# Retention: query and key rotated from even and odd projections, with the order of the expert stage's adds and layer norms changed

### Which function is being tuned?

```python
def _xpos(x, downscale=False):            # scale_vec, sin, cos as tables over position and feature pair
    ...
    sin_s = jnp.repeat(sin * scale, 2, axis=-1)
    cos_s = jnp.repeat(cos * scale, 2, axis=-1)
    x1, x2 = x[..., 0::2], x[..., 1::2]
    rot = jnp.stack((-x2, x1), axis=-1).reshape(x.shape)
    return x * cos_s[None] + rot * sin_s[None]

def _L1_attn_ref(X, W_Q, W_K, W_V):       # retention
    Q = _xpos(X @ W_Q)
    K = _xpos(X @ W_K, downscale=True)
    V = X @ W_V
    att = jnp.einsum('bnh,bmh->bnm', Q, K) * D[None]      # D: lower triangle, 0.96875 ** (n - m)
    return att @ V

def _L1_ffn_ref(x, gate_w, gate_b, W1, W2, W3, Ws1, Ws2, Ws3):
    ...                                   # dw: weights of the best 2 of 8 experts for each token
    h = jax.nn.silu(jnp.einsum('td,eid->tei', xt, W1)) * jnp.einsum('td,eid->tei', xt, W3)
    y = jnp.einsum('tei,edi,te->td', h, W2, dw)
    z = jax.nn.silu(xt @ Ws1.T) * (xt @ Ws3.T) @ Ws2.T
    return (y + z).reshape(B, S, D)

x = x + 0.5 * _L1_ffn_ref(_layernorm(x, axis=-1), ...)
x = x + _L1_attn_ref(_layernorm(x, axis=-1), ...)
x = x + 0.5 * _L1_ffn_ref(_layernorm(x, axis=-1), ...)
```

### What does the change do?

The weights of query and key are split into even columns and odd columns when they are rounded, and the swapped copies go. One group is now a query or key for 512 tokens: 12 matmuls for odd and even together, then VectorE makes four products with the tables and one sum, and GpSimd one difference. The low parts of the scores, half of them VectorE's before, are all GpSimd's. The first two of four groups of a sequence stand ahead of the rest: for the first sequence right behind the experts' loop, for the second ahead of the last four products of the first. In the experts, four steps instead of two carry two `down`s, the late ones write to banks 6 and 7, two instead of four `down`s trail, and the statistics, the normalisation and the transposes for the first sequence's retention stand at earlier steps. Its core:

```diff
-        FIRST_DOWN, TWO_DOWNS = 6, (18, 24)
+        FIRST_DOWN, TWO_DOWNS = 6, (18, 22, 26, 28)
...
+        LATE_DOWNS = [downs_after[i][1] for i in TWO_DOWNS]
+        down_bank = [6 if n in LATE_DOWNS else 4 for n in range(NU)]
...
-        RET_QK = [(m, oc, half) for half in range(NHALF) for m in range(2) for oc in range(DC)]
+        RET_QK = [(m, half) for half in range(NHALF) for m in range(2)]
...
 GpSimd
+            def rotation(b, groups):
+                for g in groups:
+                    m, half = RET_QK[g]
...
+                    nc.gpsimd.tensor_tensor(rot[:, g % 2, 0, :], rot[:, g % 2, 0, :], rot[:, g % 2, 1, :], ALU.subtract).then_inc(r_even.sem, 1)
+                    for n, (which, chunk) in enumerate(((2, 1), (0, 0))):
+                        pool.wait_ge(r_qhi.sem, r_qhi.at(b, 2 * g + n + 1))
+                        nc.gpsimd.tensor_tensor(rq_lo[:, m, chunk, cols], rot[:, g % 2, which, :], fl(rq_hi[:, m, chunk, cols]),
+                                                ALU.subtract).then_inc(r_qlo.sem, 1)
...
                 for i, (nh, mt, c0) in enumerate(RET_STEPS):
-                    if i % 2:
-                        continue
                     pool.wait_ge(r_athi.sem, r_athi.at(b, i + 1))
+                if b < B - 1:
+                    rotation(b + 1, (0, 1))
...
             experts(0, 3)
+            rotation(0, (0, 1))
 VectorE (DVE)
-                    if m == 0 and i in (NU - 2, NU - 1):
-                        ln_normalise(0, l + 1, i - (NU - 2))
...
+                    if m == 0 and LN_AFTER < i <= LN_AFTER + 4:
+                        k = i - LN_AFTER - 1
+                        ln_normalise(0, l + 1, k // 2, range(2 * (k % 2), 2 * (k % 2) + 2))
...
+            def rotation(b, groups):
+                for g in groups:
+                    m, half = RET_QK[g]
...
+                    nc.vector.tensor_tensor(to[:, 1, :], odd, sine, ALU.mult).then_inc(r_sine_odd.sem, 1)
...
+                    nc.vector.tensor_tensor(odd, odd, cosine, ALU.mult).then_inc(r_cosine_odd.sem, 1)
...
+                    nc.vector.tensor_tensor(to[:, 2, :], even, sine, ALU.mult).then_inc(r_sine_even.sem, 1)
+                    nc.vector.tensor_tensor(to[:, 0, :], even, cosine, ALU.mult).then_inc(r_cosine_even.sem, 1)
...
+                    nc.vector.tensor_tensor(to[:, 2, :], odd, to[:, 2, :], ALU.add).then_inc(r_odd.sem, 1)
...
-                def scores_lo(i):
 TensorE (PE)
+            def rotation(b, groups):
+                for g in groups:
...
+                    if g % 2 == 0:
+                        x_ready(b, 4, half)
+                    if g >= 2:
+                        pe.wait_ge(r_odd.sem, r_odd.at(b, g - 1))
+                    elif b:
+                        pe.wait_ge(r_decayed.sem, r_decayed.at(b - 1, RS - 2 + 2 * g))
+                    for chunk, sig in ((1, r_odd_ready), (0, r_even_ready)):
+                        cols = slice(chunk * P, (chunk + 1) * P)
+                        for c in range(DC):
+                            last = split3(bank[2 * (g % 2) + chunk], r_hi[:, m, c, cols], r_lo[:, m, c, cols],
+                                          x16[:, b, c, half, 0, :], x16[:, b, c, half, 1, :], c == 0, c == DC - 1)
+                        last.then_inc(sig.sem, 1)
...
-                for k in range(4):
-                    if k == 1:
-                        pe.wait_ge(x_added.sem, x_added.before(b, l))
-                    rotated(k)
                 for t in range(TPH):
                     values_of(t)
-                for k in range(4, 8):
-                    rotated(k)
+                rotation(b, (2,))
                 for t in range(TPH, TT):
                     values_of(t)
-                for i in range(TPH + 2):
+                rotation(b, (3,))
+                for i in range(SCORES_FIRST):
                     scores(i)
                 for t in range(TPH):
                     mix(t)
+                for i in range(SCORES_FIRST, SCORES_LN):
+                    scores(i)
...
+                if b < B - 1:
+                    rotation(b + 1, (0, 1))
                 for t in range(TPH, TT):
                     mix(t)
```

More of the change, by code:

```diff
@@ L49, in shape_tables @@
     down = (f(1.0) / scale).astype(f)
-    rows = [np.repeat(x, 2, 1).T.reshape(DC, P, S) for x in
-            (cos * scale, sin * scale, cos * down, sin * down)]
-    xpos = np.stack(rows, 0).transpose(2, 0, 1, 3).astype(f).copy()
+    xpos = np.stack([x.T for x in (cos * scale, sin * scale, cos * down, sin * down)], 1).astype(f).copy()
     diff = np.arange(S)[None, :] - np.arange(P)[:, None]
@@ L219, in build_program @@
     place["at"] = phase0
-    ra_ = sb("ra_", [P, 2, HALF], f32)
-    rb_ = sb("rb_", [P, 2, HALF], f32)
+    rot = sb("rot", [P, 2, 3, HALF], f32)
+    ra_ = sb("ra_", [P, 4, HALF], f32)
     rq_hi = sb("rq_hi", [P, 2, DC, S], f32r)
@@ L524, in build_program @@
         TRAILING = range(at_down, NU)
-        WEIGHTS_AFTER = {0: 2, 6: 3, 13: 4, 15: 5, 17: 6, 20: 7, 24: 8}
+        LATE_DOWNS = [downs_after[i][1] for i in TWO_DOWNS]
+        down_bank = [6 if n in LATE_DOWNS else 4 for n in range(NU)]
+        down_before = [max([k for k in range(n) if down_bank[k] == down_bank[n]], default=None) for n in range(NU)]
+        WEIGHTS_AFTER = {0: 2, 7: 3, 13: 4, 15: 5, 17: 6, 20: 7, 24: 8}
+        LAST_OF_FIRST = down_no[NX - 1, 1]
+        LN_AFTER = next(i for i in range(NU) if LAST_OF_FIRST in downs_after[i])
+        assert LN_AFTER + 4 < NU
         assert sorted(DOWNS) == sorted(UPS)
-        RET_QK = [(m, oc, half) for half in range(NHALF) for m in range(2) for oc in range(DC)]
-        MIX_BANK = [4, 5, 6, 7, 4, 5, 2, 3]
+        RET_QK = [(m, half) for half in range(NHALF) for m in range(2)]
+        N_RET_SPLIT = 5
+        MIX_BANK = [(4, 5, 6, 7, 4, 5, 6, 7), (4, 5, 6, 7, 4, 5, 2, 3)]
+        SCORES_FIRST, SCORES_LN = 6, 8
         RET_STEPS = [(nh, mt, max(0, mt - nh * TPH) * P) for nh in range(NHALF) for mt in range((nh + 1) * TPH)]
@@ L799, in retention @@
                     rsqrt_ln(of_x, l_next, half)
[L800 to L804, removed]
+                rotation(b, (2, 3))
                 for i, (nh, mt, c0) in enumerate(RET_STEPS):
-                    if i % 2:
-                        continue
                     pool.wait_ge(r_athi.sem, r_athi.at(b, i + 1))
-                    nc.gpsimd.tensor_tensor(at_lo[:, mt, c0:], ra_[:, 0, c0:], fl(at_hi[:, mt, c0:]),
-                                            ALU.subtract).then_inc(r_atlo[0].sem, 1)
+                    nc.gpsimd.tensor_tensor(at_lo[:, mt, c0:], ra_[:, i % 4, c0:], fl(at_hi[:, mt, c0:]),
+                                            ALU.subtract).then_inc(r_atlo.sem, 1)
+                if b < B - 1:
+                    rotation(b + 1, (0, 1))
             ffn(0, 0)
@@ L1071, in experts @@
                     silu_hi(i)
-                    if i in (0, 7):
-                        logits_copy(i // 7)
+                    if i in (0, 8):
+                        logits_copy(i // 8)
                     if i == 2:
                         ln_hi(1, l, 0)
-                    if i in (2, 9):
-                        router_exponential(i // 9)
-                    if i == 4:
+                    if i in (2, 10):
+                        router_exponential(i // 10)
+                    if i == 5:
                         ln_hi(1, l, 1)
+                    if m == 0 and i == NU - 2:
+                        ln_hi(0, l + 1, 0)
                     if i in WEIGHTS_AFTER:
@@ L1091, in retention_weights_hi @@
                 act.wait_ge(ret_in.sem, 16 * 3)
[L1092 to L1103, removed]
+                if part == 2:
+                    nc.scalar.activation(r_hi[:, part], r_raw[:, part], copy, scale=l_inv[:, 2:3]).then_inc(r_hi_done.sem, 1)
+                    return
+                raw = r_raw[:, part].rearrange("p c (i two) -> p c i two", two=2)
+                for odd in range(2):
+                    nc.scalar.activation(r_hi[:, part, :, odd * P:(odd + 1) * P], raw[:, :, :, odd], copy,
+                                         scale=l_inv[:, 2:3]).then_inc(r_hi_done.sem, 1)
+            def rotation(b, groups):
+                for g in groups:
+                    m, half = RET_QK[g]
+                    for n, (which, chunk, sig) in enumerate(((2, 1, r_odd), (0, 0, r_even))):
+                        act.wait_ge(sig.sem, sig.at(b, g + 1))
+                        nc.scalar.activation(rq_hi[:, m, chunk, half * HALF:(half + 1) * HALF], rot[:, g % 2, which, :],
+                                             copy).then_inc(r_qhi.sem, 1)
             def retention(b, l):
[L1106 to L1109, removed]
                 def v_hi(t):
@@ L1178, in ln_variance, with ln_normalise @@
                 nc.vector.tensor_tensor(ve_, ve_, dev_, ALU.add).then_inc(ln_var.sem, 1)
-            def ln_normalise(b, l, half):
+            def ln_normalise(b, l, half, tiles=range(TPH)):
```

(115 more changed lines are left out.)

100 lines of the change are left out of this document (48 added, 52 removed).

### Where does the old version spend its time?

How to read it: one execution, slowest core, us unless ns; L and a number is a source line. 1 busy time by engine, 2 the same in 40 slices (tenths; PEclk the granted TensorE clock), 3 DMA queues, 4 the chain that set the end, 5 groups by cost and what they waited for, 6 DMA issues and landing times.

```text
span 1788.8 us, 26888 instructions
## 1 busy us (share of the span) xinstructions
PE 1672.2 (93%) x9403; PEld 975.2 (55%) x9403; DVE 1297.5 (73%) x2445; ACT 1224.1 (68%) x1892; POOL 1105.9 (62%) x727
## 2 busy tenths in 40 slices
PE   0998789999999999999999999998998998999998
PEld 0565345555555555555555555554664665775565
DVE  7877667777777777777776777776686769777666
ACT  6655678888988988988988888874544442325432
POOL 0564678888888878888888888864642222232222
PEclk9999899999999999999999999999999999999999
DMA  8100567788878888779878878870011200001001
GB/s 279 48 1 25 102 119 141 135 147 155 142 136 162 137 147 161 129 137 170 139 137 147 139 139 152 134 141 17 1 56 45 92 13 1 1 1 36 19 10 48
DMA packets 580507, 176.14 MB, mean 98 GB/s; under 512 B 543243, under 2 KB 579350, under 8 KB 579734
## 3 DMA queue, kind: packets, MB, share of 16 engines
q1 hardware_dynamic: 580374, 174.43, 50.9%
HBM read 38.04 MB, written 2.10 MB: 22 GB/s over the span
## 4 chain that ended last, share of the span: by engine, by line
PE 72%; DVE 9%; POOL 2%; issue 2%; ACT 2%; SPq 0%; DMA 0%; DVEq 0%; POOLq 0%; ACTq 0%
PE banks L1771 23%; PE banks L1772 23%; PE banks L1773 23%; DVE X L1637 1%; DVE XN L1184 1%; POOL sq_sum L684 1%; DVE stats L1153 1%; DVE nmax L1457 1%; DVE mo_h L1625 1%; PE banks L1869 1%; PE banks L1837 1%; DVE x L1190 1%; PE banks L1870 1%; PE banks L1838 1%; PE banks L1781 0%
## 5 line engine op out<-in xcount | busy, mean ns | idle before, releaser
L737 POOL TENSOR_TENSOR Pl<-Pm,Ph 128x1024 f16<-128x1024 f32 x256 | 546.5, 2135 | 52.8 <-ACT Ph L954 51.9
L944 ACT ACTIVATE Pm<-banks,nbias,s_scale 128x1024 f32<-128x1024 f32 x256 | 308.1, 1204 | 135.5 <-DVE nbias L1459 135.3
L1457 DVE TENSOR_REDUCE nmax<-banks 128x1 f32<-128x1024 f32 x256 | 312.6, 1221 | 111.2 <-PE banks L1773 110.2
L954 ACT ACTIVATE Ph<-Pm 128x1024 f16<-128x1024 f32 x256 | 268.3, 1048 | 1.2
L716 POOL TENSOR_TENSOR rp_b<-rp_s,rope 128x512 f32<-128x512 f32 x128 | 162.9, 1273 | 149.7 <-ACT rp_s L921 149.7
L1496 DVE SCALAR_TENSOR_TENSOR X<-banks,rinv,X 128x256 f32<-128x256 f32 x256 | 112.7, 479 | 156.8 <-PE banks L1773 156.8
L790 POOL TENSOR_TENSOR mT_lo<-mo_h,mT_hi 128x512 f16<-128x512 f32 x72 | 83.9, 1166 | 223.6 <-ACT mT_hi L1056 223.5
L1771 PE MATMUL banks<-QK_hi 128*128 128x512 f16 x512 | 196.9, 384 | 5.1 <-DVE QK_lo L1533 2.7
L1771 PE MATMUL banks<-PT_hi,V_hi 128*128 128x512 f16 x512 | 194.6, 380 | 3.2 <-DMA PT_lo<-Pl 3.2
L1772 PE MATMUL banks<-QK_lo,QK_hi 128*128 128x512 f16 x512 | 195.4, 382 | 0.0
L1773 PE MATMUL banks<-QK_hi,QK_lo 128*128 128x512 f16 x512 | 195.3, 381 | 0.0
(11 more groups left out here) (246 smaller groups left out, 4177.6 us busy)
## 6 DMA issues: line engine op xcount, KB each, us to landing
moe_raw<-in_L_ffn_W SPq DMA_DIRECT2D x72, 128.0 KB, 2.3
w_all<-in_L_attn_w_qkv SPq DMA_DIRECT2D x3, 2048.0 KB, 16.5
a_raw<-in_L_attn_w_qkv SPq DMA_DIRECT2D x24, 256.0 KB, 3.0
PT_hi<-Ph SPq DMA_TRANSPOSE x256, 3.4
PT_lo<-Pl SPq DMA_TRANSPOSE x256, 3.4
xpos<-in_t_xpos SPq DMA_DIRECT2D x4, 1024.0 KB, 5.4
raw_gu<-in_L_ffn_w_gate_up SPq DMA_DIRECT2D x2, 1024.0 KB, 7.3
X<-in_L_attn_x SPq DMA_DIRECT2D x2, 1024.0 KB, 13.2
```

The lines of the kernel that those rows point to most:

```text
L737: nc.gpsimd.tensor_tensor(Pl[:, z % 4, :], Pm[:, k, :], Ph[:, z % 4, :], ALU.subtract).then_inc(pl_done.sem, 1)
L944: nc.scalar.activation(Pm[:, k, :], two_banks[z % 2][:], ACT.Exp, bias=nbias[:, z:z + 1], scale=s_scale[:], accum_out=rsum[:, z:z + 1]).th ...
L954: nc.scalar.activation(Ph[:, z % 4, :], Pm[:, (base * SLOTS + z) % 3, :], copy).then_inc(ph_done.sem, 1)
L1457: nc.vector.tensor_reduce(nmax[:, z:z + 1], two_banks[z % 2][:], AX, ALU.max, negate=True).then_inc(max_done.sem, 1)
```

### What were the times without the change?

| | |
|---|---|
| time, median of 3 runs | 1790.19 us (1789.66 to 1793.61) |
| profiled execution: time | 1790.9 us |
| profiled execution: span in the trace | 1788.8 us |
| TensorE (PE) busy | 1672.2 us, 93% of the span |
| VectorE (DVE) busy | 1297.5 us, 73% |
| ScalarE (ACT) busy | 1224.1 us, 68% |
| GpSimd (POOL) busy | 1105.9 us, 62% |
| chain of waits: share on PE, on DVE | 72%, 9% |
| first expert layer, first to last `up` or `down` matmul | about 1331 to 1505 us |
| retention of both sequences | about 1506 to 1620 us |
| second expert layer | about 1620 to 1789 us |

### What was expected?

TensorE was taken to bound retention, with VectorE close behind, and VectorE the end of the first expert layer. The sum 20.7 - 6 + 5 + 1, about 21 us saved, gave 1769 us, range 1758 to 1780.

### Faster or slower?

The kernel now needs 1.7% less time.

The kernel after takes 1761.24 us in the median of four runs (1759.46 to 1762.65). The kernel before, run beside it, took 1790.7 us, so the change gives 29.5 us: the ratio is 0.9832, with a 95% interval of 0.9815 to 0.9849.

The account below looks back on a forecast made before the run.

Parts of the forecast that it names:

- two terms of the sum: Retention: 20.7 us gained from fewer matmuls less 6 for waits; expert layers: 5 us gained in the first, 1 in the second.
- 96 matmuls of 0.216 us, 20.7 us: Retention's query and key projections: the swapped-weight matmuls go, 48 per sequence, each starting 0.22 us after the other; 20.7 us gained.
- 6 for new waits: Retention: TensorE waits on GpSimd's added work before scores and value products, charged at 3 us a sequence.
- VectorE "follows": Retention: VectorE shrinks along with TensorE, rotation from 24 to 20 operations a sequence and six low parts of scores gone.
- About 2 us of wait before the fifth block of scores: Retention, each sequence: TensorE waits about 2 us while GpSimd's difference and two low parts, some 4 us, stand ahead.
- A like wait before the first product with the values: Retention, each sequence: TensorE waits again before the first product with the values, within the 3 us charged.
- The strongest case against: GpSimd bounds both retention passes: about 12 us a sequence returns, experts gain nothing, 1796 us; slower by over 0.2%: 0.04.
- 5 us in the first layer and 1 in the second: Expert layers: earlier sums, statistics, normalisation and half-token projections return 5 of 6.7 idle us; two fewer trailing steps give 1.

### Why the time came out at 1761 us

The forecast was 1769 us, in a range of 1758 to 1780; measured were 1761.24. Direction and range held, the range in part by luck: two terms of the sum were off in opposite ways. Retention gave 9.3 us where 14.7 were forecast, and the expert layers 20.9 where 6 were.

- **The main cause.** It was the reordered expert layers more than the cheaper projections: with the expert changes alone the kernel took 1777.72 us against 1793.08 beside it, 15.4 us less; with the retention changes alone 1782.55, 10.5 less. The traces put about 4 us more where the two meet: with the experts alone TensorE waited 4.20 us for the second half of a layer norm before the old projections, and in the full change the new projections begin on the first half, without that wait.
- **The matmuls: right in kind, too large in size.** The forecast took 96 matmuls of 0.216 us, 20.7 us, and charged 6 for new waits, so 14.7 remained. Retention became 9.3 us shorter, so waits and the clock took back 11.4, not 6. Running those projections twice in the new kernel, which puts TensorE's work back, lengthened retention by 11.0 us.
- **The step that failed there** was that VectorE "follows", since its rotation shrinks from 24 to 20 operations, with new waits only where the scores begin. Directly behind the first expert layer it does not follow. Ahead of the values' low parts stand the experts' last adds and statistics, the low parts of the layer norm and ten operations of the rotation at 0.6 us, all on VectorE; GpSimd's and ScalarE's parts of that rotation; and 14 short variance steps, which took 4.8 us beside GpSimd's operations and 1.5 us in the kernel before. TensorE waited 5.17 us, then ran 24 matmuls in 5.0 us instead of 2.8 because the granted clock had fallen to half. With the variance steps moved behind the first values they took 1.5 us, but VectorE then stood idle for 2.33 us until ScalarE, behind GpSimd, had the values' high parts; the wait split into 2.8 and 2.4 us and retention shortened by 0.9 us only. With 2.1 us of statistics taken from VectorE ahead of the rotation, the first expert layer and retention together shortened by 2.3 us in the trace. So the wait is that of a chain over three engines, which begins late because VectorE is still busy with the experts' end.
- **GpSimd's share: half right.** About 2 us of wait before the fifth block of scores were forecast and came, 1.70 us in the first sequence and 1.71 in the second. A like wait before the first product with the values did not come. GpSimd's part in the wait behind the experts was not charged. The strongest case against, GpSimd as the bound of both passes, did not happen: it was busy 58 of 104 us.
- **The experts: mis-sized, in the main by a part that was not looked at.** The forecast was 5 us in the first layer and 1 in the second; the layers became 13.7 and 7.2 us shorter. Only their last steps had been priced. With the early steps alone (the router's operations behind the adds, the second half of its choice and the transposes a step later) the kernel took 1783.69 us against 1793.08, 9.4 less; in the trace 5.8 us went from the first layer and 4.6 from the second. That leaves 7.9 and 2.6 us for the rest, where the forecast had 5 and 1. The early steps had held TensorE for 2.35 and 2.54 us per layer. The waits for the adds were in the trace of before, 14.4 us in all; the forecast looked at those of the first layer's end alone.
- **The clock was left out of the sum.** In the first expert layer the mean granted clock rose from 0.97 to 1.00. Three hundredths of 175 us are about 5 us, an estimate, and they came back as the waits went; in retention it fell behind the new wait, which took 2.2 us away again.

### What carries over to other kernels?

Price every part of a diff in the stage where it acts, even if the headline names another: the order of the experts' early steps, with a dozen operations of 0.22 us in front of the one that frees a bank, was worth about as much here (9.4 us) as all of retention's change with its 96 matmuls fewer (10.5). When work is taken off an engine that is busier than the next one by less than 1 us in 26, count only up to where the next one becomes the bound, and look for its backlog at the border to the stage before. An engine that is busy in front of a wait need not be all of its cause: when its work was moved it stood idle, and the wait came back in two parts. Follow the chain through every engine that has a link in it. A wait of TensorE costs itself and, where the granted clock falls behind it, a stretch at half speed as well.

### What did the runs show of the hardware?

TensorE's clock fell behind some waits and not behind others. After the wait of 5.17 us the matmuls ran at 1.2 GHz from the first ones on (0.18 to 0.22 us apart); after the one of 2.54 us in the first expert layer of the kernel before, nine matmuls still started 0.11 us apart and the next ones 0.21; after those of 1.70 and 1.71 us before the scores the clock stayed at 1.00. The same wait in the same place need not fare alike: with retention alone changed, where the code up to there is the same, the wait of 2.54 us in the first expert layer was followed by no half clock, and in the kernel before the wait of 2.35 us was followed by it in the first expert layer and not in the second.

Some operations of VectorE lasted longer beside GpSimd. Three variance steps of 128 x 4 took 1.20 to 1.23 us in the kernel after and ended with a GpSimd operation; with the same steps moved to where GpSimd was idle or at work on 128 x 4 elements, none took over 0.17. In the kernel before, the rotation's sum of two tiles that both lie in SBUF, the memory beside PSUM, took 0.69 us at the least, and 0.99 to 1.33 in the nine of sixteen that began well inside one of GpSimd's low parts. The sum that replaces it, with one operand in PSUM, took 0.68 us all eight times, and the products with an operand in PSUM kept to 0.68 to 0.70 beside GpSimd. That it is the operands' place that decides was not tested by itself.

The stretch ahead of the first expert layer, which no edit touches, ended between 1330.3 and 1336.1 us of the trace in the eight kernels, a spread as wide as some of the effects looked for. Stages within a trace settled what the spans could not.
